# New orders for the woven stages of a 4-layer attention/FFN kernel, with filler products placed in front of chosen chunks

## The chip, the cores and the metric

The kernel runs on one core of a Trainium2 chip. The core has five engines that run their own instruction streams and wait for each other through semaphores: PE (TensorE, matrix products), DVE (VectorE), ACT (ScalarE), POOL (GpSimd) and SP (SyncE, which issues most transfers). The metric is the time of one execution in microseconds (us), median of several runs; lower is better.

## The reference: four layers on 4 sequences of 512 tokens

`x` and `ctx` have shape (4, 512, 256), and all arithmetic is float32. Eight blocks follow each other, each adding its result to `x` after a layer norm:

```python
x = x + L0_xattn(ln(x), ctx)   # 16-head local attention, window 128, 16 global tokens
x = x + L0_ffn(ln(x))          # light FFN for all tokens, heavy FFN for 256 tokens of each
                               # sequence, picked by 50 steps of coordinate descent
x = x + L1_xattn(ln(x), ctx)   # attention in a band of +-20
x = x + L1_ffn(ln(x))          # router over 8, 4 dense experts, a depthwise convolution
x = x + L2_xattn(ln(x), ctx)   # linear attention, sparse focused features
x = x + L2_ffn(ln(x))          # 8 experts, top 2, and a shared expert
x = x + L3_xattn(ln(x), ctx)   # two attentions, norms, a small FFN
x = x + L3_ffn(ln(x))          # gated FFN with int weights
```

The four sequences do not depend on each other, but each one's eight blocks do.

## The kernel before: two lanes woven by a string of letters

The work of one sequence `b` is split into `first(b)` (layers 0 and 1 and the first part of layer 2) and `second(b)` (the rest of layer 2, and layer 3). The program has four stages. Stage 0 runs `first(0)` alone. Stages 1 and 2 run `first(b)` woven with `second(b - 1)`. Stage 3, the last, runs `first(3)` followed by `second(3)` in one lane (lane 0), woven with `second(2)` in the other (lane 1).

Every engine's program is written with generators that `yield` the name of a chunk before they emit that chunk's instructions. `interleaved` draws from the two lanes in the order that a string gives: the string `WEAVE` for stages 1 and 2, the string `END` for stage 3, a letter `f` for the next chunk of lane 0 and `s` for the next of lane 1. One string sets the order on all five engines at once. Nothing reorders anything afterwards: each engine runs its chunks in this order, and an instruction that waits holds up all that stands behind it on its engine.

The chunks that matter here, with what they are on PE:

- `u0` to `u39` of `first`: the units of the local attention. Each has small score products (L648, L649, L660, L664), transposes of the probabilities (L673, L679), and the products with the values (L695, L713). ACT takes an exponential (L1605) between a unit's scores and the rest. `wo0`, `wo1`, `kt1`, `kp`, `r`, `vp`, `xt1`, `light` follow.
- `c0` to `c47`: the coordinate descent. Each is a 128x1 product (L877) that DVE reduces (L2066), with a share of the dense FFN's products (L730, L753) behind it on PE.
- of `second`: `qt`, `y`, `yt`, `o4` (linear attention), `xt5`, `r5`, `g8`, `u8` (router, shared expert), `s5` (which tokens go to which expert, L1051), `s5b` (POOL scatters the rows to DRAM, L1502), `s5c` (SP loads them back sorted, L1319), and then `t0` to `t16`, the 15 expert tiles. A tile chunk is two transposes (L1066), 16 small products and 4 wider ones (L576 in the profile). Then `gather`, the shared expert again (`g9`, `u9`, `y90`, `y91`), `joined`, layer 3 (`v61` to `f6`), `xt7`, `m0` to `m5`, `y70`, `y71`.

PE writes into 8 PSUM banks. `room(key, bank)` waits until the bank's last content has been read and gives the bank to a new key. Layer norms go from DVE (statistics, L1820, L1823) to POOL (L1383, L1384) and back (L1831), and then PE transposes the result (`normed_T`, L591).

The kernel has filler products already: `keep_clock(o, n)` (L582) multiplies a bf16 identity with a 128x512 bf16 constant into a bank that is about to be overwritten. In stage 0 every attention unit has 3, and `xt2` and `xt3` have 58 and 18. In lane 0 of stage 3, `xt5`, `xt6` and `xt7` of `second(3)` have 18, 18 and 46 if they are in the set `ALONE`, which holds the chunks of the unbroken run of `f` that ends `END`:

```python
ALONE = set(SECOND[-(len(END) - len(END.rstrip("f"))):])
```

Before, `END` ends in two `f`, so `ALONE` holds `y70` and `y71`, and none of the three applies.

Of the kernel before, what the change touches and what calls it, by code (L numbers as in the profile page):

```python
# [15 lines left out]
NB, S, D = 4, 512, 256  # L16
# [115 lines left out]
FIRST = ["n0", "k0", "n0a", "k1", "f0", "k2", "f1", "k3", "f2", "xt0", "f3"] + [f"q{g}" for g in range(NG)]  # L132
# [4 lines left out]
SECOND = ["n4", "n4a", "xt4", "qp"] + [f"qf{i}" for i in range(1, 13)] + ["qt", "y", "yt", "o4", "n5", "n5a", "xt5", "r5"]  # L137
# [5 lines left out]
WEAVE = ("ffffsffffsfffsfsssffffffsfsfsfssfssffsffsssfsfsfsfsffsffsffsssffsffssfsfsfsfffffsfssfsfsfsfsffsffsfs"
         "fsffsfffsfffsfssffsssfffsffffssfffffsfsfsfsfsffffffffffffssfffsfsffsffsfsfsfsfsffsfsffsfsfssfffffsff"
         "ssffsffsfsfssfsfsffsfsssfsffsffffsffffs")

END = ("ffsffsffffsfffsfffssffffffffffssfsffsfsfssffsffssfsfffffsfsffsfsffsfsffffsssffsfffsfffffffffssfffffs"
       "ffffffsfffffffsffffffffffffffffssffsffsfffffffsfffsffsfffffffffffsfffsfsfffffsfsffsffffffffffsfsfssf"
       "fsfsffsfffsffffssfsfffssfsffssfsfffffffssffsssfffsfsfsfsffsffsffsffsffsfffsfsffffsfffsfsfffsffffsffs"
       "fsfffffffssfsfsfffffsfsffffffsff")  # L150
# [12 lines left out]

def interleaved(first, second):

    for stage in range(NB):
        run = [chain(first(stage), second(stage)) if stage == NB - 1 else first(stage), second(stage - 1) if stage else iter(())]
        coming = [next(r, None) for r in run]  # L170
# [8 lines left out]
def lane_of(b):  # L179
    return 0 if b == NB - 1 else 1  # L180
# [13 lines left out]
def network(nc, x_in, ctxT_in, ctxs_in, first_in, second_in, experts_in, heads_in, wint_in, cols_in, rows_in, const_in, constb_in, out):  # L194
    stack = ExitStack()
    with stack:
# [327 lines left out]
        def psb(key):  # L524
            return ps[:, PLACE[key][0], :]
# [1265 lines left out]
        def _(dve):  # L1791
# [768 lines left out]
```

How the kernel before makes its waits and increments, by code:

```python
        def got(eng, key):  # L527
            eng.wait_ge(psum_filled[PLACE[key][0]], PLACE[key][1] + 1)
            return psb(key)
# [1 line left out]
        def in_sbuf(eng, key):  # L532
            eng.wait_ge(psum_taken[PLACE[key][0]], PLACE[key][1] + 1)
# [1 line left out]
        def wait_piece1(eng, b, i):  # L536
            n = len(PIECES1) * b + i
            eng.wait_ge(chunk1_loaded[n % NSLOT1], 16 * (n // NSLOT1 + 1))
# [1 line left out]
        def wait_piece2(eng, b, i):  # L541
            if lane_of(b) == 0:
                wait_piece1(eng, NB, i)
                return
            n = len(PIECES2) * b + i
            eng.wait_ge(chunk2_loaded[n % NSLOT2], 16 * (n // NSLOT2 + 1))
# [12 lines left out]
            def room(key, at):  # L560
                assert key not in PLACE, key
                PLACE[key] = (at, placed[at])
                if placed[at]:
                    pe.wait_ge(psum_taken[at], placed[at])
                placed[at] += 1
                return psb(key)
# [1 line left out]
            def full(ins, key):  # L569
                ins.then_inc(psum_filled[bank(key)], 1)
# [13 lines left out]
            def normed_T(b, s, half, n, banks, idle=0):  # L584
                o = [room((b, f"xT{s}", h), next(banks)) for h in range(2)]
                keep_clock(o[0], idle)
                for t in range(NT):
                    pe.wait_ge(xn_ready[half], NT * n + t + 1)
                    for h in range(2):
                        ins = T.transpose(o[h][:, tok(t)], xn[half][:, t, h * P:(h + 1) * P], ident)
                        if t == NT - 1:
                            full(ins, (b, f"xT{s}", h))
```

## Time and profile before

| | |
|---|---|
| median of 3 runs | 1726.69 us (1715.48 to 1730.38) |
| profiled execution | 1715.02 us, its span 1713.2 us |
| mean granted TensorE clock | 0.927 of full |
| PE busy | 1531.2 us (89% of the span) |
| DVE / ACT / POOL busy | 1000.3 / 577.0 / 252.9 us |
| fillers (L582) | 169 products, 43.1 us busy |

The profiled execution is 11.7 us shorter than the median of the three runs and lies at their lower end. Stage 0 runs from 8.8 to 268.2 us of the span, stage 1 to 677.2, stage 2 to 1083.5; in stage 3 `first(3)` ends at 1389.6, and the last product at 1710. The clock that the chip grants to TensorE has two levels in this trace, full (1.00, 2.4 GHz) and half (0.50, 1.2 GHz); a stretch's PEclk is the mean of the two over its time.

### The profile page before, as it was taken

What the parts mean: (1) busy time and instruction counts of PE and PEld (TensorE: products, weight loads), DVE (VectorE), ACT (ScalarE), POOL (GpSimd) and SP (SyncE); (2) the same over time, 40 slices, a digit from 0 to 9 for tenths busy, and PEclk for the clock granted to TensorE, in tenths of its full rate; (3) what the DMA queues carried; (4) which work ended last, traced back from release to release, by engine and by line L of the source; (5) the groups of instructions that cost most, each with busy time, mean ns of one, the idle gap of its engine ahead of it and who ended that gap; (6) DMA issues with size and microseconds to landing.
All of it is one profiled execution on the core that took longest, in us unless ns stands there. A gap on an engine that the chain in (4) does not pass through costs nothing.

```text
span 1713.2 us, 24286 instructions
## 1 busy us (share of the span) xinstructions
PE 1531.2 (89%) x8321; PEld 1035.6 (60%) x8336; DVE 1000.3 (58%) x3572; ACT 577.0 (34%) x1270; POOL 252.9 (15%) x349
## 2 busy tenths in 40 slices
PE   7998899799999889799999979978999896898879
PEld 3565655557866556466876656545667664685545
DVE  3446566654565776755456586656655666435552
ACT  2546112335352121344453221235352222222220
POOL 2001111111121110102031020110211121203010
PEclk9999899679999899888999989959999998998989
DMA  9000102016531102004551010300235330662100
GB/s 368 2 27 31 49 16 77 11 40 207 181 92 55 50 28 104 26 1 145 193 158 59 31 63 3 109 21 1 86 108 177 108 108 19 201 204 88 37 19 25
DMA packets 42456, 142.47 MB, mean 83 GB/s; under 512 B 4832, under 2 KB 20192, under 8 KB 39904
## 3 DMA queue, kind: packets, MB, share of 16 engines
q1 hardware_dynamic: 39264, 132.53, 22.7%
q0 software_dynamic: 3072, 8.39, 1.5%
q8 instruction: 69, 1.13, 0.3%
q14 instruction: 51, 0.42, 0.1%
HBM read 123.74 MB, written 17.17 MB: 82 GB/s over the span
## 4 chain that ended last, share of the span: by engine, by line
PE 73%; DVE 15%; ACT 4%; issue 3%; POOL 2%; DMA 2%; SPq 0%; DVEq 0%; POOLq 0%; ACTq 0%
PE ps L576 42%; PE ps L730 3%; PE ps L753 3%; PE ps L664 3%; PE ps L679 2%; PE ps L877 2%; PE ps L582 2%; ACT one L1605 2%; PE ps L591 1%; PE ps L713 1%; DVE small L1820 1%; PE ps L660 1%; PE ps L949 1%; DVE ps L1989 1%; PE ps L607 1%
## 5 line engine op out<-in xcount | busy, mean ns | idle before, releaser
L576 PE MATMUL ps<-xnT,ring 128*128 128x512 f32 x544 | 252.9, 614 | 2.8 <-DVE two L1870 1.6
L1989 DVE CUSTOM_DVE_ANT_0 ps<-ps,constb 128x288 f32<-128x288 f32 (+2 forms) x256 | 99.5, 430 | 136.3 <-PE ps L664 99.9
L576 PEld LDWEIGHTS ps<-xnT,ring 128*128 128x128 f32 x544 | 104.8, 197 | 121.8 <-issue 115.6
L1605 ACT ACTIVATE one<-ps,small 128x288 f32<-128x288 f32 (+2 forms) x256 | 104.9, 459 | 129.2 <-DVE small L1989 127.8
L576 PE MATMUL ps<-ring,two 128*128 128x256 f32 x516 | 130.8, 398 | 8.4 <-DVE two L2383 6.0
L1535 ACT ACTIVATE one<-ps 128x512 f32<-128x512 f32 (+2 forms) x226 | 103.1, 477 | 103.3 <-PE ps L679 32.5
L877 PEld LDWEIGHTS ps<-small,onesk 128*128 128x128 f32 x384 | 68.1, 199 | 80.8 <-DVE small L2066 53.3
L576 PEld LDWEIGHTS ps<-ring,two 128*128 128x128 f32 x516 | 98.6, 200 | 29.1 <-issue 7.9
L576 PE MATMUL ps<-two,ring 128*128 128x128 f32 (+1 forms) x768 | 110.5, 297 | 6.1 <-DVE two L2317 6.1
L1383 POOL TENSOR_SCALAR small<-small 128x4 f32<-128x4 f32 x44 | 12.9, 293 | 691.0 <-DVE small L1823 690.9
L576 PEld LDWEIGHTS ps<-two,ring 128*128 128x128 f32 x768 | 93.9, 193 | 16.6 <-issue 16.4
L664 PE MATMUL ps<-one 32*128 32x288 f32 (+1 forms) x384 | 71.9, 452 | 32.4 <-ACT one L1605 18.0
L1535 ACT ACTIVATE two<-ps 128x256 f32<-128x256 f32 (+1 forms) x126 | 54.7, 443 | 112.2 <-PE ps L1066 38.6
L753 PE MATMUL ps<-ring,one 128*128 128x256 f32 x256 | 86.5, 434 | 0.0
L679 PE MATMUL ps<-const,one 128*128 128x128 f32 x448 | 85.0, 311 | 0.0
L1863 DVE TENSOR_TENSOR x<-x,ps 128x512 f32<-128x512 f32 x56 | 38.4, 686 | 77.6 <-PE ps L576 75.4
L877 PE MATMUL ps<-small,onesk 128*128 128x1 f32 x384 | 64.1, 236 | 18.8 <-DVE small L2066 18.2
L2066 DVE TENSOR_SCALAR_CACHE_REDUCE small<-small,ps 128x4 f32<-128x4 f32 x176 | 38.8, 221 | 64.5 <-PE ps L877 62.2
L576 PE MATMUL ps<-ring,one 128*128 128x256 f32 x300 | 71.8, 389 | 1.1 <-issue 0.6
L730 PE MATMUL ps<-one,ring 128*128 128x512 f32 x128 | 71.2, 653 | 0.0
L679 PEld LDWEIGHTS ps<-const,one 128*128 128x128 f32 x448 | 53.3, 154 | 28.5 <-issue 27.2
L664 PEld LDWEIGHTS ps<-one 32*128 32x128 f32 x384 | 34.1, 210 | 58.6 <-ACT one L1605 20.9
(359 smaller groups left out, 2876.7 us busy)
## 6 DMA issues: line engine op xcount, KB each, us to landing
ring<-in_experts SPq DMA_DIRECT2D x60, 768.0 KB, 4.5
ring<-in_first SPq DMA_DIRECT2D x16, 1024.0 KB, 4.9
ring<-in_first SPq DMA_DIRECT2D x12, 768.0 KB, 4.3
ring<-in_wint SPq DMA_DIRECT2D x12, 768.0 KB, 4.2
ring<-in_second SPq DMA_DIRECT2D x8, 768.0 KB, 4.7
two<-slots_in SPq DMA_DIRECT2D x9, 640.0 KB, 6.0
slots_out<-two SPq DMA_DIRECT2D x45, 128.0 KB, 4.4
ring<-in_second SPq DMA_DIRECT2D x8, 512.0 KB, 4.2
```

Source lines behind the costliest of these rows:

```text
L576: ins = T.matmul(out_, lhs(k), rhs(k), start=start and k == ks[0], stop=stop and k == ks[-1])
L582: T.matmul(o, identb, KB("mask0")[:, 0:512], start=True, stop=True)
L664: full(T.matmul(o[:, 0:WIN[qt]], q, Kf[r, g, WSTART[qt]:WSTART[qt] + WIN[qt]], start=True, stop=True), keys[j])
L679: ins = T.transpose(o[:, tok(j * len(blocks) + c)], probs[:, slot_of(u), j, start:start + P], ident)
L730: ins = T.matmul(o, heavy(m)[0][:, k, :], xhT[:, k, :], start=(k == 0), stop=(k == 1))
L753: ins = T.matmul(ot, hH[:, m, tok(t)], heavy(m)[1], start=False, stop=(m == 7))
L877: ins = T.matmul(chain[:, n:n + 1], onesk[:, :], rs[:, n % 2:n % 2 + 1], start=True, stop=True)
L1535: taken(A(dst, o if src is None else src(o), ACT.Copy), key)
L1605: taken(A(probs[:, slot_of(u), j, 0:WIN[qt]], psb((b, "S", u, j))[:, 0:WIN[qt]], ACT.Exp, bias=nm[:, u % 2, j:j + 1], scale=-1.0), (b, "S" ...
L1863: taken(V.tensor_tensor(xs, xs, got(dve, key), ALU.add), key)
L1989: V.tensor_tensor_reduce(out=o, in0=o, in1=KB("mask0")[:, WOFF[qt]:WOFF[qt] + WIN[qt]], scale=-1.0, scalar=BIG, op0=ALU.add, op1=ALU.min, ...
L2066: V.tensor_scalar(jc, ev, level, 0.0, ALU.min, ALU.add, accum_out=rs[:, n % 2:n % 2 + 1]).then_inc(rowsum_ready, 1)
```

## The change: other strings, and digits that place fillers

The strings `WEAVE` and `END` are replaced. Two strings of digits of the same length are added, `WEAVE_IDLE` and `END_IDLE`: a digit is a number of filler products that stand in front of the chunk at that place. `idling` wraps a lane on PE and sets `to_idle` when a chunk begins; the next `room` emits that many fillers, behind its wait for the bank and ahead of the chunk's own products. On the other engines only the order changes. Stage 0 has no new digit and keeps its order.

```diff
-WEAVE = ("ffffsffffsfffsfsssffffffsfsfsfssfssffsffsssfsfsfsfsffsffsffsssffsffssfsfsfsfffffsfssfsfsfsfsffsffsfs"
+WEAVE = ("fffffsfffsfffsfsfssffffffffsfsfsffffsfsfsfssfssfffsfsfsffffffsffsffsffsffsssffsffssfsffssffffffffsss"
...
-       "fsfffffffssfsfsfffffsfsffffffsff")
+       "sfffffffssfsfsffssfsffsfffffffff")
...
+WEAVE_IDLE = ("0000101000000000000000010000000000000000000000000010000010101111000001101100000000000000000000000000"
...
+END_IDLE = ("0000000000111020000000111100000000000000000000000020001000000100101110201010111100100000000010000001"
...
+def idle_of(stage):
+
+    idle = "0" * len(FIRST) if stage == 0 else END_IDLE if stage == NB - 1 else WEAVE_IDLE
+    return [[int(n) for n, (l, _) in zip(idle, order_of(stage)) if l == lane] for lane in range(2)]
...
+            to_idle = [0]
+
             def room(key, at):
...
                 placed[at] += 1
+                while to_idle[0]:
+                    to_idle[0] -= 1
+                    T.matmul(psb(key), identb, KB("mask0")[:, 0:512], start=True, stop=True)
                 return psb(key)
+
+            def idling(chunks, named, idle):
+
+                names = iter(zip(named, idle))
+                for name in chunks:
+                    yield name
+                    to_idle[0] = next(n for chunk, n in names if chunk == name)
...
-            interleaved(first, second)
+            def first_idling(b):
+                return idling(first(b), FIRST, idle_of(b)[0])
+
+            def second_idling(b):
+                stage, lane = min(b + 1, NB - 1), lane_of(b)
+                return idling(second(b), SECOND, idle_of(stage)[lane][-len(SECOND):])
+
+            interleaved(first_idling, second_idling)
```

The digits add 17 fillers in each of stages 1 and 2 and 41 in stage 3. The new `END` ends in nine `f`, so `ALONE` now holds `xt7` to `y71`, and `xt7` gets its 46: 121 fillers more in all.

In stages 1 and 2 lane 1 now comes later. `qt` stood before `u8` and stands before `u16`; `o4`, `xt5`, `r5`, `g8` and `u8` move from between `u11` and `u20` to between `u24` and `u34`. Tiles `t0` to `t8` stood between `u30` and `u39`; now `t0` to `t2` stand behind `kp`, `t3` behind `xt1`, and `t4` to `t16` before `c0` to `c12`. PE in stage 1, where the expert tiles stood before, among attention units (L664, L679, L708, L713, L685):

```order
L664 MATMUL ps<-one 128x288 x2
L1066 MATMUL ps<-const,two 128x128 x2
L576 MATMUL ps<-two,ring 128x128 x8
L576 MATMUL ps<-ring,two 128x256 x2
L708 MATMUL ps<-one 128x128
L713 MATMUL ps<-one 32x128 x8
L679 MATMUL ps<-const,one 128x128 x4
L664 MATMUL ps<-one 128x288 x2
```

And PE of the change, where they stand now, between steps of the coordinate descent (its L905 is L877 of before, L1094 is L1066, L604 is L576, L758 is L730):

```order
L905 MATMUL ps<-small,onesk 128x1
L758 MATMUL ps<-one,ring 128x512
L1094 MATMUL ps<-const,two 128x128 x2
L604 MATMUL ps<-two,ring 128x128 x8
L604 MATMUL ps<-ring,two 128x256 x2
L905 MATMUL ps<-small,onesk 128x1
L758 MATMUL ps<-one,ring 128x512
L1094 MATMUL ps<-const,two 128x128 x2
L604 MATMUL ps<-two,ring 128x128 x8
L604 MATMUL ps<-ring,two 128x256 x2
```

A tile that was followed by a unit's transposes and scores is now followed by a 128x1 product of the descent and two dense products of the FFN.

PE of the change in stage 1, up to the first tiles: `s5` (L1079, L1051 of before), the rest of unit 35's work and `y80` stand just ahead of these rows; here are the last units, `y81` (the four from `ring,two`), `wo0` to `kp`, and then `t0` and the following tiles (L1094).

```order
L736 MATMUL ps<-one 128x128
L741 MATMUL ps<-one 32x128 x8
L707 MATMUL ps<-const,one 128x128 x4
L713 MATMUL ps<-const,one 128x128
L604 MATMUL ps<-ring,two 128x256 x4
L736 MATMUL ps<-one 128x128
L741 MATMUL ps<-one 32x128 x8
L604 MATMUL ps<-ring,one 128x256 x16
L604 MATMUL ps<-ctxT,ring 128x512 x4
L604 MATMUL ps<-ring,ctxT 128x256 x8
L1094 MATMUL ps<-const,two 128x128 x4
L604 MATMUL ps<-two,ring 128x128 x8
```

The `s5` of before stood at `u22` and `t0` at `u30`; both are later now, and other work stands between them.

PE at the end of the program, before (from `h6` on; L591 is `xt7` of the last sequence, the products from `two` are `y70` and `y71` of lane 1, those from `one` lane 0's):

```order
L576 MATMUL ps<-xnT,ring 128x512 x4
L576 MATMUL ps<-ring,one 128x256 x8
L576 MATMUL ps<-xnT,ring 128x512 x4
L591 MATMUL ps<-const,xn 128x128 x8
L576 MATMUL ps<-ring,two 128x256 x12
L576 MATMUL ps<-xnT,ring 128x512 x24
L576 MATMUL ps<-ring,two 128x256 x12
L576 MATMUL ps<-ring,one 128x256 x24
```

And of the change (L610 is `keep_clock`, L582 of before; L619 is L591):

```order
L604 MATMUL ps<-xnT,ring 128x512 x4
L604 MATMUL ps<-one,ring 128x512 x4
L604 MATMUL ps<-xnT,ring 128x512 x4
L604 MATMUL ps<-ring,one 128x256 x8
L604 MATMUL ps<-xnT,ring 128x512 x8
L604 MATMUL ps<-ring,two 128x256 x24
L610 MATMUL ps<-constb 128x512 x46
L619 MATMUL ps<-const,xn 128x128 x8
L604 MATMUL ps<-xnT,ring 128x512 x24
L604 MATMUL ps<-ring,one 128x256 x24
```

Lane 1's `m4`, `m5`, `y70` and `y71` now all stand between `f6` and `xt7` of lane 0, and 46 fillers stand behind them and in front of the transposes of `xt7`. On DVE the norms' steps of lane 0 are spread among them: `n6c`, then lane 1's `m4` and `m5`, `n6d`, `y70`, then `n7` and `n7a`, then `y71`.

## Rows read from the trace of the kernel before

**Rows 1.** The page: the engines' busy time and its share of the span.

```profile
PE 1531.2 (89%) x8321; PEld 1035.6 (60%) x8336; DVE 1000.3 (58%) x3572; ACT 577.0 (34%) x1270; POOL 252.9 (15%) x349
```

**Rows 2.** The core's span and its mean granted TensorE clock.

```profile
core 0: 1713.2 us, clock 0.927
```

**Rows 3.** Windows, from u0 to u20 in stages 0, 1, 2 and 3: start:end, length, then as named.

```profile
core 0: us, PE busy (x) PEld busy (x) DVE busy (x) ACT busy (x) POOL busy (x), PEclk, DMA share, GB/s
34.10:72.40 38.30, 37.58 (x382) 19.43 (x386) 16.61 (x76) 19.80 (x52) 0.34 (x1) 1.00 0.17 70
298.00:370.00 72.00, 60.51 (x416) 38.10 (x417) 43.11 (x203) 25.61 (x62) 7.03 (x5) 0.67 0.04 15
706.60:773.30 66.70, 54.27 (x416) 34.40 (x417) 43.11 (x203) 25.50 (x62) 7.04 (x5) 0.77 0.04 16
1112.80:1164.10 51.30, 40.19 (x336) 22.98 (x336) 28.03 (x147) 21.34 (x54) 4.49 (x3) 0.60 0.05 20
```

**Rows 4.** Windows, from u20 to wo0 in stages 1, 2 and 3.

```profile
370.00:437.80 67.80, 62.72 (x548) 48.07 (x547) 34.55 (x129) 34.57 (x84) 11.80 (x24) 0.97 0.55 181
773.30:845.40 72.10, 68.67 (x547) 51.65 (x546) 34.73 (x129) 34.63 (x84) 11.68 (x24) 0.88 0.50 170
1164.10:1220.10 56.00, 49.57 (x416) 31.98 (x414) 37.44 (x159) 29.30 (x66) 5.07 (x18) 0.99 0.00 1
```

**Rows 5.** Timeline, PE: start, time, line, tiles, [idle before <- releaser].

```profile
207.31 12.47 PE L582 MATMUL ps<-constb 128*128 128x512 bf16 x56
323.72 4.00 PE L1004 MATMUL ps<-small,two 128*128 128x136 f32 x16
356.88 6.25 PE L576 MATMUL ps<-xnT,ring 128*128 128x512 f32 x8
366.49 3.70 PE L576 MATMUL ps<-xnT,ring 128*128 128x512 f32 x8
1197.65 1.95 PE L576 MATMUL ps<-rows,xnT 128*128 128x8 f32 x16
```

**Rows 6.** Timeline, POOL, SP and PE from s5 to t0 in stage 1.

```profile
373.65 0.51 PE L1051 MATMUL ps<-chosenb,constb 128*128 128x8 bf16 x14
379.03 1.26 POOL L1502 DMA_INDIRECT slots_in<-xn,slots  x1 [3.44 <-DVE slots L2298]
393.31 1.52 SPq L1319 DMA_DIRECT2D two<-slots_in  x3
397.95 0.44 PE L1066 MATMUL ps<-const,two 128*128 128x128 f32 x2
```

**Rows 7.** The page, DMA issues: the sorted rows' landing.

```profile
two<-slots_in SPq DMA_DIRECT2D x9, 640.0 KB, 6.0
```

**Rows 8.** Timeline, PE, a tile beside wo1, and steps of the descent.

```profile
447.56 0.38 PE L1066 MATMUL ps<-const,two 128*128 128x128 f32 x2
450.43 3.60 PE L576 MATMUL ps<-ctxT,ring 128*128 128x512 f32 x8
1291.79 0.38 PE L877 MATMUL ps<-small,onesk 128*128 128x1 f32 x2 [0.53 <-DVE small L2066]
1300.42 0.28 PE L877 MATMUL ps<-small,onesk 128*128 128x1 f32 x2
```

**Rows 9.** Timeline, PE, the first tile of the last sequence.

```profile
1479.24 0.66 PE L1066 MATMUL ps<-const,one 128*128 128x128 f32 x4 [2.37 <-DMA one<-slots_in]
```

**Rows 10.** Windows, xt5 to t0 of the last sequence.

```profile
1445.20:1479.20 34.00, 26.69 (x121) 17.41 (x119) 17.37 (x67) 5.10 (x13) 7.83 (x8) 0.95 0.46 153
```

**Rows 11.** Timeline, PE, DVE: the end of the program.

```profile
1653.83 3.60 PE L576 MATMUL ps<-xnT,ring 128*128 128x512 f32 x8
1665.19 1.94 PE L591 MATMUL ps<-const,xn 128*128 128x128 f32 x8 [7.76 <-DVE xn L1831]
1667.58 6.30 PE L576 MATMUL ps<-ring,two 128*128 128x256 f32 x24 [0.45 <-DVE two L1873]
1694.32 5.34 PE L576 MATMUL ps<-ring,two 128*128 128x256 f32 x24
```

More of the change, by code:

```diff
@@ L142 @@
 SECOND += [f"m{m}" for m in range(6)] + ["y70", "y71"]
-WEAVE = ("ffffsffffsfffsfsssffffffsfsfsfssfssffsffsssfsfsfsfsffsffsffsssffsffssfsfsfsfffffsfssfsfsfsfsffsffsfs"
[L144 to L149, printed above, removed]
-       "fsfffffffssfsfsfffffsfsffffffsff")
+WEAVE = ("fffffsfffsfffsfsfssffffffffsfsfsffffsfsfsfssfssfffsfsfsffffffsffsffsffsffsssffsffssfsffssffffffffsss"
+         "fffsffsfsfsfsfsfffsfsfsfsfsfsfsfsfsfssfffssffffsssffsffsfsfffsssffsfffsfsfsfsfsffsfsffsfsfffsfsfsfsf"
+         "fsffsffsfsfssfsfsffsfsfssfsffsffffffsfs")
@@ L151 @@
+END = ("ffsffsfffffsffsffsffsffffffssfffsfsfsfffffssfsffsssffffffffsffsffffffsfsfffsfffsfffsffssffffffsfssss"
+       "fffffffffffsffffffffffffsfffffsfsffsffsfsfffffffffsfsffffsffffffffsfffsfsfffffsffsfsffffffffffssffff"
+       "ssfsfffffssffffssfssffsfsffssfsfsffffffsffssfsssffffsffsffsffsffsffsfffsffsfsffffsfffssfffffsffsffff"
+       "sfffffffssfsfsffssfsffsfffffffff")
 assert WEAVE.count("f") == len(FIRST) and WEAVE.count("s") == len(SECOND)
 assert END.count("f") == len(FIRST) + len(SECOND) and END.count("s") == len(SECOND)
+WEAVE_IDLE = ("0000101000000000000000010000000000000000000000000010000010101111000001101100000000000000000000000000"
+              "0100000000000000000000000000000000000000000000000010000000000000000000000000000000000000000000000000"
+              "000100000000000000000000000000000000000")
@@ new lines @@
+END_IDLE = ("0000000000111020000000111100000000000000000000000020001000000100101110201010111100100000000010000001"
+            "0000000000100000001000000000000000000000000000000000000000000000000000000010000010000000000010000000"
+            "0000000000000000000000000000000100000000002000000000000000000000000000000000000000002000000000000000"
+            "00011100000000000000000000000000")
+def idle_of(stage):
+    idle = "0" * len(FIRST) if stage == 0 else END_IDLE if stage == NB - 1 else WEAVE_IDLE
+    return [[int(n) for n, (l, _) in zip(idle, order_of(stage)) if l == lane] for lane in range(2)]
```

## The prediction, made before the changed kernel had run

> **What bounds the kernel now.** I read the page first. PE is busy for 1531.2 of 1713.2 us [rows 1] and has most of the chain that ended last (73%, DVE 15%, as the page's part on the chain says), so the time is PE's own work, plus what a low clock adds to it, plus PE's waits. The work never changes with the order of the chunks; only the other two do. The waits are 1713.2 - 1531.2 = 182 us. The mean granted clock is 0.927 [rows 2]; since the trace has only full and half clock, half clock lasts (1 - 0.927) x 2 x 1713 = 250 us.
>
> Second, windows cut at PE's chunks. From `u0` to `u20` the same units take 38.3 us in stage 0 at full clock with three fillers each, 72.0 and 66.7 us in stages 1 and 2 at a mean clock of 0.67 and 0.77 with seven and more pieces of lane 1 between them, and 51.3 us in stage 3 at 0.60, where lane 1 gives only `qt` [rows 3]. Stage 3 before is thus the nearest row for what stages 1 and 2 become: their first twenty units will stand nearly alone, as there.
>
> Third, the timeline for prices. 58 fillers in a row (56 recorded) take 12.47 us, 0.215 us each. The same eight products take 6.25 us mostly at half clock and 3.70 us at full clock, so a dense piece pays the whole factor [rows 5]. A unit pays less, since it also waits for ACT.
>
> **Term 1, units 0 to 19 of stages 1 and 2.** `o4`, `g8` and `u8` leave (3.6 busy, 3.5 from start to start), `r5` (1.95, so 1.8) and `xt5` (eight transposes, 1.94 at half clock, so 0.95): 13.2 us that run elsewhere at full clock [rows 5, 11]. What stays is stage 3's 51.3 us, `y` (4.00 at half clock, so 2.0) and `yt` (0.95) at a price between half and full clock, 4.4, and two fillers, 0.4: 56.1. With the 13.2 that is 69.3, against 72.0 and 66.7 [rows 3]: **-2.7 and +2.6**.
>
> **Term 2, units 20 to 39.** Before, 67.8 and 72.1 us hold `s5`, `y80`, `y81` (4.1), `t0` and `t1` (2.5) and seven tiles at 450.43 - 447.56 = 2.87 [rows 8], 26.7 in all: 41.1 and 45.4 for the units. In stage 3 56.0 us hold `y`, `yt`, `o4`, `xt5`, `r5`, `g8`, `u8`, `s5`, 16.5: 39.5 for the units at a clock of 0.99 [rows 4]. That becomes stages 1 and 2's too, with nine fillers more, 1.9: **+0.3 and -4.0**. With fillers fully hidden it would be 3.8 less for both.
>
> **Term 3, the rows sorted by expert.** In stage 1 `s5` is at 373.65, POOL scatters from 379.03, SP can load at 393.31, and landing takes 6.0: ready at 399.3 at the latest, 25.7 us after `s5`, where `t0` stood 24.3 behind it [rows 6, 7]. In the change PE has between the two 0.5 of `s5`, units 36 to 39 (3.6, from the timeline), `y80` and `y81` (3.6) and `wo0` to `kp` (four of 3.5): 21.7. So PE waits for a transfer, between 0 (first of three loads early) and 4 us; I take 2.5, **+5** for both stages. Behind that wait stand `t1`, `t2` and `r`.
>
> **Term 4, tiles among the descent's steps.** `t4` to `t16` now stand between steps. DVE does a step's reduction behind the tile's two gating operations. One step behind a tile waited 0.53 us, another not at all [rows 8]. 13 tiles in two stages between 0 and 0.53 give 0 to 14 us. I take the low end, since in the first row DVE was busy with a scan for the sparse features, which has no place in `c0` to `c12`: **+2**. The weights are no limit: the median load takes about as long as a tile with a step, and four slots stand ahead.
>
> **Term 5, the other fillers of stages 1 and 2.** Six each in dense places (`f0`, `k2`, `vg`, `vp`, `c21`, `kv`), 12 x 0.215: **+2.6**.
>
> **Term 6, fillers in `first(3)`.** 33 of stage 3's 41, 7.1 us at full price. About half stand in front of units that wait for ACT anyway: +4. Nine stand before `u2`, ahead of the low stretch, and may shorten it. Nothing before shows how much; the bounds are 0 and stage 0's level, 51.3 - 38.3 = 13.0. I take 6, half: **-2** in sum.
>
> **Term 7, `second(3)`.** PE waits for sorted rows again: 34.0 us from `xt5` to `t0` with 26.69 busy [rows 10], 2.37 of it just before `t0` [rows 9]. `at` and `q61` of lane 1 (1 and 3.5) move into this wait and `a1` (1) leaves it: -3.5. `xt6` covers one more of the waits between `y` and `yt`: -1. Eight fillers: +1.7. **-2.8**.
>
> **Term 8, the end.** Before, PE ends `f6` at 1653.83, does `m5`, and then waits 7.76 us for the norms of `xt7`, which start at half clock, as does `y70` (6.30 where 5.34 is full price) [rows 11]. In the change `m4`, `m5`, `y70`, `y71` of lane 1 stand there: 3.6 + 3.6 + 5.3 + 5.3 = 17.8 us, more than the 11.4 that the norms took. Their steps are now spread on DVE behind `y70` (ready at 12.5 us, and statistics, POOL, normalising add 5 to 6), so they are ready about when `y71` ends. The wait is gone, -7.8, and the half clock with it, -2. But the 46 fillers now stand behind all this and ahead of the transposes: 46 x 0.215 = 9.9 us on the path with nothing left to hide in. **+0.1**. The change gives back there what it gains.
>
> **The sum**: -0.1 - 3.7 + 5 + 2 + 2.6 - 2 - 2.8 + 0.1 = +1.1 us. Against the profiled 1715.02 that is 1716; the median of the runs shown is 11.7 us longer, so the time to expect is **1727 us**. No change.
>
> **Rivals.** *Fast: the fillers and the new order shrink the low stretches.* For it: stage 0 has no half clock in its units with three fillers each; `u19` to `u31` and the start of stage 3 now have some; the pieces that pay the whole factor have gone. Against it: in stages 1 and 2 only one filler, at `vg`, stands ahead of the stretch's start, and in stage 3 of before (0.60) it was longest just where units stood alone [rows 3]. Half of stage 0's level in three stages is 3 x 6.5 = 19.5, so 1708; all of it 39, so 1688. The Trainium skill ("TensorE: Matmul & The Clock Gate", the glossary) puts the penalty at the throttled time x (1 - K/N), half of it here. By that rule units 0 to 19 of stage 3 lose 20.5 us where the rows say 13.0, and a case in which their half clock goes in all three woven stages would end near 1667 (119 us of half clock there, so 60 less). I hold to the rows, as units wait for ACT.
>
> *Slow: the descent stalls at every tile.* DVE's order is strict: the row sum that PE's next 128x1 product needs stands behind gating that needs ACT's tanh of a product from the middle of the tile. If that exposes 1.0 us per tile, 26 tiles cost 26 where I counted 2: 1751. It decides from 0.75 us per tile, which makes it slower by over 1%. For it: ACT's GELUs and evictions come into the same stretch. Against it: the two rows show 0.53 and none [rows 8].
>
> *Fillers exposed at half clock.* The 121 products cost 26 us at full clock and up to 52 at half; if all of them are on the path, 1738, still no change that can be told.
>
> **How the numbers follow.** A measurement of this kernel tells about 1% from no change, 17 us: faster is below 1710, slower above 1744. The forecast, with its terms between their bounds (1711 to 1743), has 0.59; the fast rival 0.22; the slow one 0.11; exposed fillers 0.08, of which 0.02 over the mark. Of the fast rival 0.20 lies below 1710 and 0.03 of the forecast's own spread; above 1744 lie the slow one's 0.11, the 0.02 and 0.01 of the forecast. That gives faster 0.23, same 0.63, slower 0.14. The range 1699 to 1746 leaves out the lower third of the fast rival and most of the slow one.
>
> **What would show it.** Right: `t0` of stages 1 and 2 with a wait of 1 to 4 us for sorted rows; 46 fillers of about 10 us with PE never idle ahead of `xt7`; units 0 to 19 near 56 us in stages 1 and 2 with a clock of 0.6 to 0.7; steps with tiles without idle PE. Wrong: a mean clock above 0.95 (the fast rival), or L877's waits for DVE grown by over 15 us (the slow one), or an execution whose two levels fall in other places than here, which would move each stage by a few us either way.

## The result, and the profile after

The changed kernel takes 1733.43 us (median of 19 runs, 1726.83 to 1744.2), the kernel before 1724.25 us in the same session (19 runs, 1713.82 to 1734.21). The ratio is **1.006, with an interval of 1.0041 to 1.008**: some 10 us slower, inside the 1% that I had set as the bound of "no change", and 6 us above the 1727 us predicted. It is a small loss and a real one, since the interval excludes 1, and it excludes the forecast difference of +1.1 us as well. All ratios here leave out executions more than 1.5% above the fastest of their kernel, of which there were two in the experiments (1869.86 us at a clock of 0.799 in experiment 6, and 1737.33 us of the kernel before).

The profiled execution of the changed kernel took 1744.20 us, the longest of its 19, and that of before 1715.02 us, near the lowest of its own. The two profiles are therefore 29 us apart where the medians are 9 apart. I compare them wait by wait, and take sizes from ratios.

The page and the core of the changed kernel (engines' busy time; span and mean granted clock), against [rows 1] and [rows 2]:

```profile
PE 1560.4 (90%) x8457; PEld 1048.3 (60%) x8457; DVE 994.8 (57%) x3572; ACT 576.4 (33%) x1270; POOL 252.2 (14%) x349
PE 68%; DVE 16%; ACT 4%; DMA 4%; issue 4%; POOL 3%; SPq 0%; DVEq 0%; POOLq 0%; ACTq 0%
core 0: 1742.3 us, clock 0.926
```

PE is busy for 29.2 us more, and 1742.3 - 1560.4 = 181.9 us idle, where before had 182.0. The 121 added products (8457 against 8336 weight loads) are 26 us of the 29. PE's share of the chain fell from 73% to 68%.

Where this sits by stage: windows of stages 1, 2, `first(3)` and `second(3)` (start:end, length, busy time of each engine, granted clock, DMA share, GB/s), first of the changed kernel, then of before:

```profile
266.40:683.00 416.60, 374.82 (x2053) 255.80 (x2052) 248.54 (x895) 142.48 (x316) 61.68 (x83) 0.92 0.24 79
683.00:1097.80 414.80, 374.63 (x2052) 257.76 (x2051) 247.81 (x893) 142.41 (x316) 61.34 (x83) 0.92 0.24 81
1097.80:1417.40 319.60, 291.12 (x1722) 199.85 (x1721) 192.22 (x768) 119.59 (x273) 45.07 (x66) 0.88 0.24 78
1417.40:1739.10 321.70, 279.34 (x1218) 188.67 (x1218) 165.18 (x471) 75.43 (x154) 49.68 (x50) 0.96 0.27 87
```

```profile
268.20:677.20 409.00, 374.08 (x2035) 257.80 (x2034) 250.47 (x895) 143.01 (x316) 61.76 (x83) 0.91 0.24 81
677.20:1083.50 406.30, 371.64 (x2035) 256.23 (x2034) 250.31 (x893) 142.97 (x316) 61.62 (x83) 0.92 0.25 83
1083.50:1389.60 306.10, 272.30 (x1686) 188.27 (x1686) 192.13 (x768) 118.70 (x271) 45.21 (x66) 0.92 0.24 79
1389.60:1710.10 320.50, 270.90 (x1169) 185.77 (x1167) 166.29 (x473) 75.64 (x155) 49.75 (x50) 0.94 0.27 90
```

In stages 1 and 2 PE is busy for 0.7 and 3.0 us more and the stages are 7.6 and 8.5 us longer: waits have come in, 6.9 and 5.5 us. In `first(3)` it is the reverse: 18.8 us more busy at a lower clock, for 13.5 us of length. `second(3)` has 8.4 us more busy and is only 1.2 us longer, so waits have gone.

The windows of [rows 3] and [rows 4] in the changed kernel: `u0` to `u20` in stages 1, 2 and 3, then `u20` to `wo0` in the same stages:

```profile
295.90:349.00 53.10, 41.36 (x363) 24.86 (x363) 31.46 (x159) 22.45 (x56) 5.08 (x3) 0.68 0.06 20
712.10:765.20 53.10, 41.33 (x362) 24.84 (x362) 31.55 (x159) 22.46 (x56) 5.04 (x3) 0.68 0.05 20
1129.00:1184.70 55.70, 46.44 (x341) 25.84 (x341) 27.59 (x147) 21.55 (x54) 4.34 (x2) 0.52 0.05 18
349.00:410.10 61.10, 56.50 (x416) 35.83 (x415) 35.32 (x149) 28.36 (x64) 6.36 (x19) 0.89 0.01 2
765.20:823.10 57.90, 53.32 (x418) 34.42 (x416) 35.16 (x149) 28.36 (x64) 6.29 (x20) 0.94 0.01 2
1184.70:1239.10 54.40, 48.97 (x383) 32.45 (x381) 28.40 (x109) 27.99 (x63) 5.10 (x18) 0.83 0.00 1
```

Units 0 to 19 of stages 1 and 2 take 53.1 us where I had 56.1. In stage 3 they take 55.7 us at a clock of 0.52, against 51.3 at 0.60, although nine fillers now stand before `u2`.

Now the waits. The timeline of stage 1 around `t0` (start, duration, engine, line, operation, count, idle time before it and what ended it):

```profile
420.58 3.62 PE L604 MATMUL ps<-ring,ctxT 128*128 128x256 f32 x16
427.47 0.79 PE L1094 MATMUL ps<-const,two 128*128 128x128 f32 x4 [3.27 <-DMA two<-slots_in]
428.43 3.38 PE L604 MATMUL ps<-two,ring 128*128 128x128 f32 x16 [0.17 <-issue]
...
431.86 1.95 PE L604 MATMUL ps<-two,ring 128*128 128x128 f32 x16
...
408.72 1.26 POOL L1537 DMA_INDIRECT slots_in<-xn,slots  x1 [3.40 <-DVE slots L2333]
...
422.86 1.52 SPq L1354 DMA_DIRECT2D two<-slots_in  x3
```

PE ends `kp` at 424.2 and waits 3.27 us for the sorted rows. `t0` stands 24 us behind `s5` (403.4), as before; the trip through DRAM is as long as it was [rows 6, 7], and the work put between the two is 3.3 us shorter than that. The wait costs more than itself: the granted clock is half from 427.9 to 431.3 us, so the first tile's 16 small products take 3.38 us, where the next tile's take 1.95.

Then the steps. PE waits 0.9 us ahead of `c0`; from there to `c12`, with tiles ahead of the steps, it is idle for less than 0.1 us in all. From `c12` to `c24` it is idle for 4.1 us in stage 1 and 3.9 in stage 2, 3.1 us of it at one place, behind `joined`, where the experts' outputs are fetched from DRAM and added:

```profile
500.15 1.12 POOL L1545 DMA_INDIRECT two<-slots_out,slots  x1 [72.77 <-DMA slots_out<-two]
...
509.07 0.95 POOL L1545 DMA_INDIRECT two<-slots_out,slots  x1 [0.30 <-issue]
...
514.36 3.38 DVE L2363 SCALAR_TENSOR_TENSOR x<-two,small,x 128x256 f32<-128x256 f32 x8 [2.23 <-DMA two<-slots_out,slots]
515.39 0.38 PE L587 MATMUL ps<-constb 128*128 128x512 bf16 x1
519.74 0.38 PE L905 MATMUL ps<-small,onesk 128*128 128x1 f32 x2 [3.10 <-DVE small L2101]
```

The same operations before (its L1510 and L2328 are the L1545 and L2363 here):

```profile
481.68 1.12 POOL L1510 DMA_INDIRECT two<-slots_out,slots  x1 [23.02 <-DMA slots_out<-two]
...
490.60 0.95 POOL L1510 DMA_INDIRECT two<-slots_out,slots  x1 [0.30 <-issue]
...
497.89 3.36 DVE L2328 SCALAR_TENSOR_TENSOR x<-two,small,x 128x256 f32<-128x256 f32 x8
```

The eight gathers go out one every 1.25 us, and can start only when the last tile's outputs are in DRAM. Before, the last gather stood 7.3 us ahead of the sum and DVE waited for nothing; now the gap is 5.3 us, DVE waits 2.23 us, then adds for 3.38 us, and PE waits 3.10 us for the descent step queued behind that sum. The clock is half from 520.0 to 523.4 us.

There is a third place. From `c36` to `c47` PE is idle for 4.1 us in each of stages 1 and 2, where before it was 1.0. The new order puts lane 1's norm `n6b` ahead of `c46`; before it stood behind `c47`. Its statistics and scaling on DVE (L1855, L1858, L1874) now stand in front of the last step's reduction, and PE waits 2.65 us:

```profile
583.36 1.41 DVE L1855 BATCH_NORM_STATS2 small<-two 128x6 f32<-128x256 f32 x4
...
585.08 1.67 DVE L1874 SCALAR_TENSOR_TENSOR two<-two,small,rows 128x256 f32<-128x256 f32 x4
...
586.95 0.38 PE L905 MATMUL ps<-small,onesk 128*128 128x1 f32 x2 [2.65 <-DVE small L2101]
```

The window of [rows 10], `xt5` to `t0` of the last sequence, in the changed kernel:

```profile
1473.00:1506.20 33.20, 29.54 (x137) 18.41 (x134) 21.89 (x81) 6.97 (x17) 9.48 (x10) 1.00 0.45 155
```

PE is idle there for 3.7 us, where before it was 7.3.

The end, against [rows 11]; L610 is the fillers, L619 `xt7`, and the products from `two` are `y70` and `y71` of lane 1:

```profile
1684.42 10.60 PE L604 MATMUL ps<-ring,two 128*128 128x256 f32 x48 [1.05 <-DVE two L1908]
1694.86 10.09 PE L610 MATMUL ps<-constb 128*128 128x512 bf16 x46
1704.79 1.04 PE L619 MATMUL ps<-const,xn 128*128 128x128 f32 x8
1706.65 20.84 PE L604 MATMUL ps<-xnT,ring 128*128 128x512 f32 x48 [0.83 <-ACT xnT L1570]
1728.54 10.60 PE L604 MATMUL ps<-ring,one 128*128 128x256 f32 x48 [1.05 <-DVE one L1908]
```

PE no longer waits for the norms; what stands between `y71` and `xt7` is 10 us of fillers.

### The profile page after: what moved, and what is told of

Its sections match the earlier page's. It is cut to its first block, busy times and chain, and to the rows that moved or that the text cites. A ratio compares the mean times of both kernels' runs of the same rounds, so it can differ in the third digit from the quotient of the medians.

```text
span 1742.3 us, 24524 instructions
## 1 busy us (share of the span) xinstructions
PE 1560.4 (90%) x8457; PEld 1048.3 (60%) x8457; DVE 994.8 (57%) x3572; ACT 576.4 (33%) x1270; POOL 252.2 (14%) x349
## 4 chain that ended last, share of the span: by engine, by line
PE 68%; DVE 16%; ACT 4%; DMA 4%; issue 4%; POOL 3%; SPq 0%; DVEq 0%; POOLq 0%; ACTq 0%
PE ps L604 36%; PE ps L692 4%; PE ps L758 3%; PE ps L781 3%; PE ps L610 2%; PE ps L707 2%; ACT one L1640 2%; PE ps L905 2%; PE ps L741 2%; PE ps L619 1%; DVE small L1855 1%; PE ps L688 1%; PE ps L977 1%; DVE ps L2024 1%; POOL slots_in L1537 1%
## 5 line engine op out<-in xcount | busy, mean ns | idle before, releaser
L604 PE MATMUL ps<-xnT,ring 128*128 128x512 f32 x544 | 251.5, 611 | 4.8 <-DVE two L1905 2.0
L604 PEld LDWEIGHTS ps<-xnT,ring 128*128 128x128 f32 x544 | 103.8, 196 | 122.5 <-issue 114.1
L604 PE MATMUL ps<-ring,two 128*128 128x256 f32 x516 | 128.7, 394 | 11.0 <-DVE two L2418 7.6
L604 PE MATMUL ps<-two,ring 128*128 128x128 f32 (+1 forms) x768 | 114.6, 304 | 4.4 <-DVE two L2352 3.2
L905 PEld LDWEIGHTS ps<-small,onesk 128*128 128x128 f32 x384 | 68.4, 198 | 83.2 <-DVE small L2101 59.3
L604 PEld LDWEIGHTS ps<-ring,two 128*128 128x128 f32 x516 | 98.0, 198 | 28.2 <-DVE two L2418 9.2
L604 PEld LDWEIGHTS ps<-two,ring 128*128 128x128 f32 x768 | 97.3, 200 | 16.6 <-issue 15.4
L1418 POOL TENSOR_SCALAR small<-small 128x4 f32<-128x4 f32 x44 | 12.8, 292 | 606.7 <-DVE small L1858 606.6
L905 PE MATMUL ps<-small,onesk 128*128 128x1 f32 x384 | 63.3, 234 | 29.3 <-DVE small L2101 28.9
L707 PE MATMUL ps<-const,one 128*128 128x128 f32 x448 | 89.2, 324 | 0.0
L707 PEld LDWEIGHTS ps<-const,one 128*128 128x128 f32 x448 | 57.6, 161 | 28.2 <-issue 25.9
L604 PE MATMUL ps<-ring,one 128*128 128x256 f32 x300 | 69.5, 381 | 1.6 <-DVE one L1908 1.0
L758 PE MATMUL ps<-one,ring 128*128 128x512 f32 x128 | 68.7, 627 | 0.0
```

Source lines behind the costliest of these rows:

```text
L604: ins = T.matmul(out_, lhs(k), rhs(k), start=start and k == ks[0], stop=stop and k == ks[-1])
L707: ins = T.transpose(o[:, tok(j * len(blocks) + c)], probs[:, slot_of(u), j, start:start + P], ident)
L758: ins = T.matmul(o, heavy(m)[0][:, k, :], xhT[:, k, :], start=(k == 0), stop=(k == 1))
L905: ins = T.matmul(chain[:, n:n + 1], onesk[:, :], rs[:, n % 2:n % 2 + 1], start=True, stop=True)
```

## Experiments

Each is timed against the kernel before on its own chip; ratios are to that kernel. Experiments 1 to 4 ran on one chip, 5 to 8 on a second, 9 to 11 on a third, so a difference of two ratios from different groups carries both intervals, some 0.004 in all. Edits are made from the changed kernel unless said otherwise. Three questions: what the fillers cost, which order costs or gains, and whether fillers make half clock go away.

**1. The 46 fillers at `xt7` taken out.**

```diff
-ALONE = set(SECOND[-(len(END) - len(END.rstrip("f"))):])
+ALONE = set()
```

> The changed kernel without the 46 fillers in front of xt7 of the last sequence; all digits stay. My theory (they stand on the path behind y71, with nothing to hide in): 46 x 0.215 = 9.9 us less than the changed kernel, 1733.4 - 9.9 = 1723.5 us. Rival (without them PE waits for the norms, or the products of m0 to m5 run at half clock): the norms take the place of the fillers, 2 us less or none, 1731 to 1733 us.

Measured: 1.0041 (1.0007 to 1.0076), 1726.32 us. The end of its timeline:

```profile
1677.13 10.60 PE L604 MATMUL ps<-ring,two 128*128 128x256 f32 x48 [1.05 <-DVE two L1908]
1687.57 1.04 PE L619 MATMUL ps<-const,xn 128*128 128x128 f32 x8
```

The transposes of `xt7` follow `y71` at once: the norms were ready, and the 46 products covered nothing. In the profile they are 9.9 us. The ratio does not show that: my 9.9 us would have made it 1.0003, just below its interval, and the rival's 1731 to 1733 us (1.004 to 1.005) fits it. The timeline excludes the rival's mechanism; what took the place of the gain in the medians is not shown.

**2. All 121 fillers taken out, both new orders kept.**

```diff
+ALONE = set()
+WEAVE_IDLE = "0" * len(WEAVE)
+END_IDLE = "0" * len(END)
```

> The changed kernel with no new filler at all: the digits are zero and xt7 has none. Only the orders are new. Theory (fillers cost about their time and hold no clock): 9.9 for the 46 and 9 to 16 for the other 75 (16.1 at full price) less, 1707 to 1714 us, with a mean clock no lower than 0.926. Rival (the digits hold the clock up): low stretches grow, and the time is 1725 us or more with a clock under 0.91.

Measured: 1.0028 (1.0003 to 1.0053), 1721.75 us; mean clock of the 12 runs 0.926, of the profile 0.923. My 1707 to 1714 us (ratios of 0.990 to 0.994) missed: without its fillers the changed kernel gains only 0.3 to 0.5%, and is still slower than before. The rival's clock under 0.91 did not come either. `first(3)` takes 312.9 us, where the changed kernel took 319.6.

**3. The new order of stages 1 and 2 with its fillers, the old order of stage 3 without any new.**

```diff
+END = <as before>
+END_IDLE = "0" * len(END)
```

> Stages 1 and 2 as in the changed kernel (order and digits), stage 3 as in the kernel before (its END, no digits there, no 46). The two profiled executions put 7.6 + 8.6 = 16.2 us on stages 1 and 2 of a total of 29; scaled to the medians' 9.2 that is 5, so 1729 us. Rival (the loss lies in stage 3 alone): 1724 us or less.

Measured: 1.0119 (1.0087 to 1.015), 1733.9 us. This half alone costs more than the whole change, and four times the loss that I expected (1729 us, a ratio of 1.003).

**4. The reverse: the old `WEAVE` without fillers, the new `END` with its 41 and 46.**

```diff
+WEAVE = <as before>
+WEAVE_IDLE = "0" * len(WEAVE)
```

> Stages 1 and 2 as before, stage 3 as in the changed kernel (order, digits and the 46 fillers). By the profiled executions stage 3 lost 13.6 + 1.2 = 14.8 of 29 us, scaled to the medians 4 to 5, so 1729 us. Rival (the loss lies in stages 1 and 2 alone): 1724 us.

Measured: 1.0067 (1.004 to 1.0095), 1727.36 us; I expected 1.003. Experiments 3 and 4 together lose 0.0186 for the change's 0.006: scaling down the parts of one long execution was no way to price them.

**5. The old order up to lane 1's `t14` in stage 3, the new one behind it; no new fillers.**

```diff
+WEAVE = <as before>
-END = ("ffsffsfffffsffsffsff...
+END = ("ffsffsffffsfffsfffss... <as before up to t14, as changed behind it>
+ALONE = set(); all digits "0"
```

> A version that should beat both: stages 1 and 2 and the first part of stage 3 (up to lane 1's t14) in the order of before, the rest of stage 3 in the new order, no new filler anywhere. Theory (the new order is worth about 10 us in second(3) once the 46 fillers are gone, 320.5 against 309.6 us in the profiles, and a loss everywhere else): ratio 0.994, about 1706 us where before has 1717. Rival (the 10 us were luck of the clock's phase): ratio 0.999 to 1.001.

Measured: **0.9949 (0.992 to 0.9979)**, 1712.45 us. Faster than both kernels.

**6. The new `WEAVE` with `t0` to `t2` moved behind `xt1` and `joined` moved behind `c23`; old `END`, no fillers.**

```diff
-WEAVE = ("fffffsfffsff...ffsffssfsffssffffffffsss"
-         "fffsffsfsfsf...ssfssfffssffffsssffsffsfsfffsss...
+WEAVE = ("fffffsfffsff...ffsffssfsffssfffffffffff"
+         "ssssffsfsfsf...ssfssfffssfffffffsfssfsfsfsfsss...
+END = <as before>
+ALONE = set(); all digits "0"
```

> The new order of stages 1 and 2 with two of its waits mended: t0 to t2 stand behind xt1 instead of kp, so that the sorted rows have landed, and joined stands behind c23 instead of c20, so that the gathered rows have; n6, v61, n6a, xt6 and kq0 follow later too. No new fillers; stage 3 as before. Theory (stages 1 and 2 of the new order lose by these two waits, 4.6 and 3.3 us in each, 16 in sum, of which 12 show in the order-only kernel): those stages come back to 408 and 406 us, ratio 0.998 to 1.001. Rival (the loss is the clock's or DVE's): ratio 1.006 or more.

Measured: 1.0018 (0.9989 to 1.0046), 1725.7 us. Stages 1 and 2 take 410.3 and 409.1 us, where the unmoved order takes 414.2 and 412.8 in experiment 10 (I expected 408 and 406). But the two moves did not take the waits away: PE is idle in these stages for 80.4 us, against 79.6 in experiment 10. From `c12` to `c24` it fell from 3.7 and 3.6 us to 2.5 in each: DVE no longer waits for the gathers, and PE still waits 1.98 us for the step behind the sum. From `kt1` to `c0` it stayed (4.6 and 4.5 us), since the descent's own chain has a wait of much the same length there:

```profile
418.74 2.44 DVE L2062 CUSTOM_DVE_ANT_0 one<-xn,rows 128x256 f32<-128x256 f32 x1
...
422.18 0.65 PE L885 MATMUL ps<-const,small 128*128 128x128 f32 x4 [2.48 <-DVE small L2062]
```

PE's next chunk, `r`, needs the scores that DVE computes behind the norm `n1a`, and before, tiles `t11` to `t15` stood around it and covered that. The whole gain of 7.6 us is clock: PE is busy at half clock for 99.1 us in these two stages, against 117.8, and half of the difference is 9.3. One profile cannot say how much of that the moves brought; no half clock falls between `c12` and `c24` here, where each stage of experiment 10 has 3.4 us of it.

**7. Before, with three fillers ahead of each of units 0 to 19 in all stages, as stage 0 has them: 180 more.** Made from the kernel before.

```diff
-    idle = 3 if alone else 0
+    idle = 3 if alone or u < 20 else 0
```

> The kernel before with three fillers in front of each of units 0 to 19 in stages 1 to 3 too, as stage 0 has them: 180 more products, 38.7 us at full price. The fast rival of the prediction (a filled attention has no half clock and stage 0's 38.3 us for 20 units): units 0 to 19 of stage 3 from 51.3 to 39 us, and about 39 us less in all, ratio 0.977. My theory (units wait for ACT, and the fillers eat what they save): ratio 0.99 to 1.005.

Measured: 1.0236 (1.0196 to 1.0276), 1762.03 us. `u0` to `u20` in its stages 1, 2 and 3, then what follows `u20` up to the end of the stage (of stage 3, of `first(3)`), and its core:

```profile
301.00:375.60 74.60, 63.58 (x468) 34.03 (x475) 41.51 (x202) 25.25 (x62) 6.54 (x5) 0.89 0.03 13
719.80:795.50 75.70, 63.40 (x469) 35.41 (x476) 43.05 (x202) 25.25 (x62) 6.83 (x5) 0.89 0.04 14
1139.80:1203.60 63.80, 50.51 (x389) 24.16 (x394) 27.71 (x147) 21.41 (x54) 4.34 (x2) 0.79 0.04 15
...
375.60:690.50 314.90, 295.53 (x1516) 210.26 (x1515) 186.60 (x637) 106.06 (x223) 47.40 (x63) 0.93 0.30 98
795.50:1110.60 315.10, 295.05 (x1516) 209.58 (x1515) 186.79 (x637) 106.03 (x223) 47.27 (x63) 0.93 0.30 98
1203.60:1433.90 230.30, 211.92 (x1250) 153.90 (x1249) 144.56 (x567) 86.23 (x187) 32.23 (x48) 0.96 0.29 94
...
core 0: 1760.2 us, clock 0.928
```

The latter three in the kernel before:

```profile
370.00:677.20 307.20, 286.40 (x1515) 204.49 (x1514) 186.50 (x636) 106.02 (x223) 47.43 (x63) 0.96 0.30 100
773.30:1083.50 310.20, 290.47 (x1515) 206.53 (x1514) 186.95 (x636) 106.08 (x223) 47.29 (x63) 0.94 0.30 99
1164.10:1389.60 225.50, 205.45 (x1247) 149.94 (x1246) 144.12 (x567) 85.91 (x186) 32.40 (x48) 0.98 0.28 96
```

Against [rows 3] the clock in units 0 to 19 rises from 0.67, 0.77, 0.60 to 0.89, 0.89, 0.79, so that half clock ((1 - clock) x 2 x length) falls by 31, 14 and 14 us. But the windows become longer, by 2.6, 9.0 and 12.5 us. The 60 fillers of each are 12.9 us, so the higher clock gave 10.3, 3.9 and 0.4 us back. And behind `u20`, where nothing was added, half clock grows by 20, 10 and 14 us (by the trace's clock record; the two-digit clocks above are coarser) and the same work takes 7.7, 4.9 and 4.8 us longer. Over the span it is 253 us against 250: in these two profiles the fillers moved half clock and did not remove it. By the mean clocks of all runs (0.930 and 0.924) it is some 247 us against 261, so at most 14 us went for 38.7 us of fillers. Both my range (0.99 to 1.005) and the rival's 0.977 were too low.

**8. The changed kernel once more**, on the chip of 5 to 7. No edit.

> The changed kernel once more, on the chip of these runs, to compare its parts on one chip: ratio 1.006 by its first measurement. By the stages of its profile, with clock stretches as in the other kernels, 1.005 to 1.010; if the first measurement was luck, outside that.

Measured: 1.0076 (1.0047 to 1.0105), 1732.05 us. Its profile:

```profile
core 0: 1717.9 us, clock 0.941
```

One kernel, two profiled executions, 24 us apart (1742.3 and 1717.9). PE's busy time at half clock is 214 us in the first and 161 in the second; half of the difference is 26 us. The waits differ by 6 us (181.9 and 188.1).

**9. 92 fillers at `xt7` for 46.**

```diff
-normed_T(b, 7, h_, normed + 6, banks, fillers("xt7", 46))
+normed_T(b, 7, h_, normed + 6, banks, fillers("xt7", 92))
```

> The changed kernel with 92 fillers in front of the last xt7 instead of 46, to measure by itself what fillers on the path cost. Full price: 46 x 0.215 = 9.9 us more than the changed kernel on the same chip, ratio 1.0076 + 0.0058 = 1.013. Rival (the clock gives part back even here): under 1.010.

Measured: 1.0112 (1.0064 to 1.016), 1743.81 us. From `xt7` to the end of the program, its fillers included, PE takes 34.4 us with none, 44.3 with 46 and 54.2 with 92: full price each time. The ratio's step from 1.0076 (+0.0036, for an expected 0.0057) lies within the intervals, which are too wide to exclude the rival by themselves.

**10. The new `WEAVE` order alone: old `END`, no new fillers.**

```diff
+END = <as before>
+ALONE = set(); all digits "0"
```

> Only the order of stages 1 and 2 is new, no new fillers, stage 3 as before. Theory (5.2 and 6.7 us of the two waits, at equal clock): 12 us, ratio 1.007, between before and the kernel that also has the 34 fillers (1.0119), and above the one with the waits mended (1.0018). Rival (fillers made the loss): 1.001 or less.

Measured: 1.0051 (1.0019 to 1.0082), 1732.46 us. The order alone loses, as expected. In its profile stages 1 and 2 take 11.7 us more than before: 10.0 us more of waits, and about as much half clock (117.8 us of PE's busy time, 116.9 before).

**11. The new `END` order alone: old `WEAVE`, no new fillers.**

```diff
+WEAVE = <as before>
+ALONE = set(); all digits "0"
```

> Only the order of stage 3 is new, no new fillers, stages 1 and 2 as before. Theory (first(3) loses 7 us by its order, second(3) gains 10 to 11): ratio 0.998, and it stays above the split order (0.9949). Rival (orders add up otherwise): 1.003 or more.

Measured: **0.9945 (0.9916 to 0.9974)**, 1710.29 us, the best of all. Its `first(3)` and `second(3)`:

```profile
1078.20:1393.30 315.10, 283.15 (x1689) 195.23 (x1689) 192.14 (x768) 119.19 (x273) 45.08 (x66) 0.89 0.24 79
1393.30:1698.30 305.00, 265.94 (x1164) 182.22 (x1164) 165.42 (x471) 75.38 (x154) 48.39 (x50) 0.97 0.28 92
```

`second(3)` is 15.5 us shorter than before, `first(3)` 9.0 us longer at a lower clock, 6.5 us in sum; this profile is the fastest of its 12 runs, and the rest of its lead lies in stages that the edit leaves alone. I had expected 0.998, which is above the interval. Experiment 5, with the old order for most of `first(3)`, has the same ratio, so that loss cannot be told in the medians.

## Why the prediction came out as it did

The terms can be regrouped into the three parts that the experiments separate. Ratios are turned to us at 1724 us.

| part | predicted | measured |
|---|---|---|
| order of stages 1 and 2, no fillers (terms 1 to 4 less 4.6 of fillers) | -1.4 | +9 (3 to 14), experiment 10 |
| order of stage 3, no fillers (waits and half clock of terms 7, 8) | -14.3 | -9 (-4 to -14), experiment 11 |
| 121 fillers net (4.6, terms 5 and 6, 1.7, 9.9) | +16.8 | +5 to +8 with both orders new (experiment 2, against the change and 8; by the intervals 0 to 15) |

The second row is right, at the edge of its interval; the third is right in sign and too large. "No change" came out since the errors partly cancel, which is luck; the first row is the one that failed.

Where it failed can be read from all thirteen profiles, since PE's work is the same in each: its busy time, less half of the part at half clock, is 687 to 690 us in stages 1 and 2 together wherever no filler was added there (seven profiles). The rest is waits and half clock. PE's idle time in the two stages is 67.0 to 69.9 us in the five profiles with the old `WEAVE` and 78.1 to 82.9 us in the eight with the new one. By place, stages 1 and 2 together:

| PE idle, us | before | changed | experiment 10 | experiment 6 |
|---|---|---|---|---|
| start to `kt1` | 37.6 | 36.6 | 37.4 | 37.7 |
| `kt1` to `c0` (`t0`, `c0`) | 0.0 | 8.7 | 8.9 | 9.1 |
| `c0` to `c12` | 0.0 | 0.0 | 0.0 | 0.2 |
| `c12` to `c24` (`joined`) | 1.2 | 8.0 | 7.3 | 5.0 |
| `c24` to `c36` | 4.3 | 0.8 | 0.8 | 0.7 |
| `c36` to `c47` (`n6b`) | 2.0 | 8.2 | 8.2 | 8.2 |
| `c47` to the end | 24.5 | 19.7 | 16.8 | 19.5 |
| all | 69.6 | 82.0 | 79.6 | 80.4 |
| PE busy at half clock | 116.9 | 111.2 | 117.8 | 99.1 |

- **Terms 1 and 2 held where they stand, and the clock took it back elsewhere.** Units 0 to 19 took 53.1 us for 56.1 at a clock of 0.68, inside the 0.6 to 0.7 named. Up to `kt1` experiment 10 has 12.8 us less of PE busy at half clock than before, worth 6.4 us, for the 8.4 that the two terms are without their fillers. But over both stages half clock is what it was (117.8 and 116.9): 3.4 us of it or more follow the wait behind `joined` in all 14 stages that have it (seven profiles), where none of the ten with the old `WEAVE` has any between `c12` and `c24`, and up to 3.4 us follow the wait at `t0` in 11 of the 14. No term priced that.
- **Term 3 held for the wait itself**: 3.27 us at `t0` in stage 1 and 3.2 in stage 2, for 2.5 (0 to 4). With 0.9 us more ahead of `c0` and the half clock behind it, the place cost more than the +5.
- **Term 4 held where I looked and missed the place next to it.** Among `c0` to `c12` there is no wait; the slow rival, a stall at every tile, is wrong. The step that failed is that behind `t0` I priced nothing in the descent but the tiles' gating. Tiles later by 18.5 us (first gather at 500.15 for 481.68) make `joined` wait: 2.23 us for the gathers and 3.10 us of PE behind the sum, some 6 us of idle time in the two stages; and `n6b`, now ahead of `c46`, brings 6 more. Neither sum nor rival had them. Against them stand 3.5 us less from `c24` to `c36` and 5 to 8 us less behind `c47`. The waits add up to the loss of experiment 10, 10.0 of 11.7 us. What no experiment shows is a version without them: experiment 6 left PE as idle as experiment 10, and its ratio (1.0018) and that of experiment 10 (1.0051) overlap.
- **Term 6 cannot be told, and the order beside it was not priced.** I took 6 us from a shorter low stretch behind nine fillers, -2 in sum. In the five profiles with the 33 fillers `first(3)` takes 312.6 to 319.6 us, 316.3 in the mean; without them 312.9 and 315.1 (experiments 2 and 11): some +2 for -2, in a scatter of 7. Before it takes 306.1. So the loss there is the order's: experiment 11 has PE busy at half clock in `first(3)` for 63.2 us, before 40.1, which is 11.5 us by half. I had not priced that.
- **Term 7 held in size.** `xt4` to `nt` took 242.6 us for 247.8; 3.5 of the 5.2 us is a piece of lane 1 that moved behind `nt`, which leaves -1.7 for my -2.8 (-5.1 in the profile of experiment 8). The wait for sorted rows went from 7.3 to 3.7 us of idle PE, -3.65 for the -3.5 forecast. Terms 7 and 8 together have 12.3 us of waits fewer in stage 3; experiment 11 has 71.0 us of idle PE there for 83.3, the same 12.3, and gives 6.3 of them back in half clock.
- **Term 8 held.** `nt` to the end took 79.2 us for 72.6, less the same 3.5: +3.1 for my +0.1 (+1.4 in experiment 8), with no wait ahead of `xt7`, and 10.09 us of fillers on the path (predicted 9.9). Experiments 1 and 9 show the full price. `ALONE` is computed from the `f` at the end of `END`; these 46 products are a side effect of the new order.

**The fast rival is wrong.** Its mark was a mean clock above 0.95; the 19 runs have 0.931 on average, where before has 0.923 to 0.927 on the chips of the experiments. That rise is 14 to 27 us less of half clock, and 34 in experiment 8 (0.934 for 0.924 on one chip), worth 7 to 17 us by half, for 26 us of fillers. With the other orders not even that came: 87 fillers cost 0.0122 (experiment 4 against 11) where their time alone is 0.0109, 34 cost 0.0068 (3 against 10) where it is 0.0042, and 180 cost 0.0236 (experiment 7) where it is 0.0225, all within their intervals of full price. Experiment 7 shows why: half clock taken from the units gives little back, and it returns further on. The Trainium skill ("TensorE: Matmul & The Clock Gate", Terms) puts the penalty at the throttled time x (1 - K/N), half here. By it the 31, 14 and 14 us should have given back 15.6, 7 and 7; the rows show 10.3, 3.9 and 0.4. The rule is right only for the half clock in which PE is busy, and that fell by 24.3, 10.8 and 8.6 us, half of which is 12.1, 5.4 and 4.3. What is then left, 1.8, 1.5 and 3.9 us, is no matter of the clock: the 60 fillers added 14.6 to 15.2 us of PE time at full clock for the 12.9 of back-to-back ones, and PE's idle time changed by -0.5, -0.1 and +2.2 us. Behind `u20`, where PE has the same work and few waits, 20.0 us more of it at half clock, with 1.4 us less of waits, made stage 1 7.7 us longer.

The forecast's rival of exposed fillers has a slip of its own: full price for all 121 adds 26.0 - 16.8 = 9.2 us to the sum, which is 1736 and not 1738.

What stays open: why the changed kernel's fillers lose less than those of the other orders. If the parts were additive at full price, both orders and 121 fillers would give 1.0051 x 0.9945 + 0.0151 = 1.015, and 1.006 and 1.0076 were measured. The clock goes with it (0.931 and 0.934, for 0.927 in experiments 3 and 4), but no run here shows which fillers did it. The two orders alone do not quite add up either, 1.0051 x 0.9945 = 0.9996 for the 1.0028 of experiment 2, though that lies within the intervals.

## What to carry to other kernels

Price a filler at its whole duration, or more where it stands among small products (by some 15% in experiment 7), and take something off only where the trace shows the engine waiting at that very place; a higher clock in the window where they stand proves nothing until the windows behind it are read too. When work that goes through DRAM is moved, follow the whole trip to its last consumer: here the load in front of the tiles was priced and the gathers behind them were not. Look at the in-order queue of every engine that a chain of small steps passes through: a norm of 3.5 us on DVE in front of one step cost PE 2.65 us. And add to a wait the half clock that may follow it. Time order and fillers apart: the best version here (0.9945) is the new order of stage 3 alone, hidden in a change that as a whole lost 0.6%.

## What the runs showed of the hardware that I had not expected

- Fillers did not hold full clock where PE still waited between them. In experiment 7's stage 3 units with three fillers each, PE busy for 50.51 of 63.8 us, have a clock of 0.79; stage 0's, PE busy for 37.58 of 38.3, have 1.00 [rows 3].
- A wait of 3 us costs more than 3 us. Behind the 3.27 us at `t0` the same 16 products take 3.38 us at half clock and 1.95 a tile later, and the wait behind `joined` was followed by half clock in 14 of 14 stages.
- Half clock falls in other places from one execution of the same kernel to the next: 214 and 161 us of PE's busy time, for spans of 1742.3 and 1717.9 us. A difference of under 20 us between two single profiles of this kernel says nothing on the change unless the waits and the half clock are read apart: the waits in stages 1 and 2 of these two are 82.0 and 82.7 us.
